# A two-layer relational graph network on one core: the first stage's work dealt out anew between the engines

## What was changed

- `xt_lo` is computed on VectorE straight from PSUM, with no copy `xt`; GpSimd no longer does it.
- The sums of fours of `prod` move from one VectorE reduction to two GpSimd additions (`add_halves`, `add_pairs`).
- The bias of layer 2 is no longer a matmul of ones by rows, but a ScalarE copy into the bank `ZB` (`seed_z`), twice in each group. The bias of layer 1 stays with ScalarE, written as a copy of a broadcast column.
- `ht_hi` and `ht_lo` have two buffers, `zg` has three.
- The normalisation of group g goes one step later, in two halves; so does the edge sum on TensorE (`late`). The loop body has 12 groups for 4. The index work on GpSimd is spread a little differently.

```diff
...
-A_IT = (SINGLE - A_PRO) // 4
-A_END = A_PRO + 4 * A_IT
+A_UN = 12
+A_IT = (SINGLE - A_PRO) // A_UN
+A_END = A_PRO + A_UN * A_IT
...
-        ht_hi, ht_lo = (sb(s, [P, 2, G], F32R) for s in ("ht_hi", "ht_lo"))
+        ht_hi, ht_lo = (sb(s, [P, 2, 2, G], F32R) for s in ("ht_hi", "ht_lo"))
...
-        zg = sb("zg", [P, 2, 4, D])
-        xt = sb("xt", [P, 2, G])
+        zg = sb("zg", [P, 3, 4, D])
...
# GpSimd
-            def low_x(g, k, m=P):
-
-                b = g.at % 2
-                pool.wait_ge(xt_copied, g.times(2, 1 + k))
-                nc.gpsimd.tensor_tensor(xt_lo[:, b, k, 0:4 * m], xt[:, k, 0:4 * m],
-                                        xt_hi[:, b, k, 0:4 * m].bitcast(F32), ALU.subtract).then_inc(xt_split, 1)
+            def add_halves(n):
+
+                four = prod[:, n.at % 2, :].rearrange("p (k i) -> p k i", i=4)
+                pool.wait_ge(ea.prod, n.at + 1)
+                nc.gpsimd.tensor_tensor(four[:, :, 0:2], four[:, :, 0:2], four[:, :, 2:4],
+                                        ALU.add).then_inc(ea.half, 1)
+
+            def add_pairs(n):
+
+                b = n.at % 2
+                four = prod[:, b, :].rearrange("p (o b i) -> p o b i", o=4, i=4)
+                pool.wait_ge(ea.half, n.at + 1)
+                if n.at >= 2:
+                    pool.wait_ge(ea.agg, n.at - 1)
+                nc.gpsimd.tensor_tensor(msg[:, b, :].rearrange("p (b o) -> p o b", o=4), four[:, :, :, 0],
+                                        four[:, :, :, 1], ALU.add).then_inc(ea.red, 1)
...
             for k in range(NG + 1):
...
-                if not past(g3):
-                    low_x(g3, 0, size(g3))
-                    low_x(g3, 1, size(g3))
                 for n in ns:
+                    add_halves(Idx(n))
                     if n + A_LEAD < NCH:
                         src_gather(Idx(n + A_LEAD))
-                while slots_done < min(2 * NCH, 2 * (k + 1) if k < SINGLE else 2 * SINGLE + 4 * (k + 1 - SINGLE)):
+                    add_pairs(Idx(n))
+                while slots_done < min(2 * NCH, 2 * (k + 1) + (k + 1) // 6):
...
# ScalarE
-            def xt_copy(g, k, m=P):
+            def high_x(g, k, m=P):
...
-                nc.scalar.copy(xt[:, k, 0:4 * m], psum[:, XT[k], 0:4 * m])
                 nc.scalar.copy(xt_hi[:, b, k, 0:4 * m], psum[:, XT[k], 0:4 * m]).then_inc(xt_copied, 1)
+            def seed_z(g, q, m=P):
+
+                if q or g.at > 0:
+                    act.wait_ge(z_added, g.times(2, q))
+                else:
+                    act.wait_ge(opened, 3)
+                nc.scalar.copy(psum[0:m, ZB, :].rearrange("p (a d) -> p a d", a=2),
+                               b2_seed[0:m, :].unsqueeze(1).broadcast_to([m, 2, D])).then_inc(z_seeded, 1)
...
-            def step(g, ns):
+            def step(g, ns, late):
+                if not past(g1):
+                    seed(g1, 1, size(g1))
+                if g.at > 0:
+                    deviation(before, size(before))
+                seed_z(g, 1, size(g))
                 if not past(g1):
                     relu(g1, 0, size(g1))
-                if ns:
-                    carry_rows(ns[0])
+                if g.at > 0:
+                    normalise(before, 0, size(before))
+                for n in late[0:1]:
+                    carry_rows(n)
+                if g.at > 0:
+                    normalise(before, 1, size(before))
                 if not past(g1):
                     relu(g1, 1, size(g1))
+                    seed_z(g1, 0, size(g1))
+                for n in late[0:1]:
+                    aggregate_copy(n)
                 if not past(g2):
                     seed(g2, 0, size(g2))
-                if ns:
-                    aggregate_copy(ns[0])
-                if not past(g2):
-                    seed(g2, 1, size(g2))
-                deviation(g, size(g))
...
                 if not past(g3):
-                    xt_copy(g3, 0, size(g3))
-                    xt_copy(g3, 1, size(g3))
-                if len(ns) > 1:
-                    carry_rows(ns[1])
-                normalise(g, size(g))
+                    high_x(g3, 0, size(g3))
+                    high_x(g3, 1, size(g3))
...
# VectorE
+            def low_x(g, k, m=P):
+
+                b = g.at % 2
+                dve.wait_ge(xt_copied, g.times(2, 1 + k))
+                if g.at >= 2:
+                    dve.wait_ge(h_done, g.times(2, -2))
+                nc.vector.tensor_tensor(xt_lo[:, b, k, 0:4 * m], psum[:, XT[k], 0:4 * m],
+                                        xt_hi[:, b, k, 0:4 * m].bitcast(F32), ALU.subtract).then_inc(xt_split, 1)
...
-            def step(g, ns):
+            def step(g, ns, late):
                 add_x(g, 0, size(g))
-                if ns:
-                    chunk_messages(ns[0])
-                    sum_messages(ea, ns[0])
-                add_x(g, 1, size(g))
+                if g.at > 0:
+                    inverse(before, size(before))
+                statistics(g, 0, size(g))
+                if g.at > 0:
+                    scaled_mean(before, size(before))
+                if not past(g2):
+                    low_x(g2, 0, size(g2))
+                    low_x(g2, 1, size(g2))
                 if more:
                     low_h(g1, 0, size(g1))
-                statistics(g, 0, size(g))
+                add_x(g, 1, size(g))
+                for n in ns[0:1]:
+                    chunk_messages(n)
                 if more:
                     low_h(g1, 1, size(g1))
...
                 statistics(g, 1, size(g))
...
                 before_moments(g)
                 moments(g, size(g))
...
-                scales(g, size(g))
...
# TensorE
             def layer2(g, q, m=P):
 
-                pe.wait_ge(h_split, g.times(2, 2))
-                if g.at > 0 or q > 0:
-                    pe.wait_ge(z_added, g.times(2, q))
-                nc.tensor.matmul(psum[0:m, ZB, :], ones_r[:, 0:m], b2_rows[:, :, :].rearrange("p a d -> p (a d)"),
-                                 start=True, stop=False)
-                for a in range(2):
-                    t = 2 * q + a
-                    for j in range(2):
+                b = g.at % 2
+                pe.wait_ge(z_seeded, g.times(2, 1 + q))
+                for j in range(2):
+                    pe.wait_ge(h_split, g.times(2, 1 + j))
+                    for a in range(2):
+                        t = 2 * q + a
...
-            def step(g, ns):
+            def step(g, ns, late):
                 g1, g3 = g.plus(1), g.plus(3)
                 if not past(g1):
                     layer1(g1, 0, size(g1))
+                for n in ns[0:1]:
+                    chunk_weights(n)
                 layer2(g, 1, size(g))
                 if not past(g1):
                     layer1(g1, 1, size(g1))
-                if ns:
-                    next_weights(ns[0])
-                    aggregate(ns[0])
+                for n in late[0:1]:
+                    aggregate(n)
                 if not past(g3):
                     transpose_x(g3, 0, size(g3))
                     transpose_x(g3, 1, size(g3))
...
                 if not past(g1):
                     layer2(g1, 0, size(g1))
...
```

More of the change, by code:

```diff
@@ L70, with __init__ @@
 class Idx:
-    def __init__(self, at, i=None, by=4):
+    def __init__(self, at, i=None, by=A_UN):
         self.at, self.i, self.by = at, i, by
@@ L259, in __init__ @@
                 self.prod = sem(f"{ph}_prod")
+                self.half = sem(f"{ph}_half")
                 self.red = sem(f"{ph}_red")
@@ L271, in program @@
                                     "y"))
-        LD_CONST, LD_LATE = 4 * 16, 9 * 16
+        LD_CONST, LD_LATE = 6 * 16, 7 * 16
         def col(tensor, n):
@@ L333, in y_store @@
                 sp.wait_ge(y_done, g.times(1, 1))
-                sp.dma_start(group(y, g.n) if m == P else tail(y), zg[0:m, g.at % 2]).then_inc(y_out[g.at % 2], 16)
+                sp.dma_start(group(y, g.n) if m == P else tail(y), zg[0:m, g.at % 3]).then_inc(y_out[g.at % 3], 16)
             def x_load(g, m=P):
@@ L360, in step @@
                     x_load(g4, size(g4))
+                for n in late:
+                    agg_store(n)
                 if g.i is None and g.at == NG + 1 - ALONE:
-                    agg_store(Idx(NCH - 1))
                     first_loads()
@@ L456, in _ @@
             p_slots(sp, ((0, later_loads),))
-            sp.wait_ge(y_out[0], 16 * ((NG + 2) // 2))
-            sp.wait_ge(y_out[1], 16 * ((NG + 1) // 2))
+            for r in range(3):
+                sp.wait_ge(y_out[r], 16 * ((NG - r) // 3 + 1))
             for r in range(8):
@@ L528, in _ @@
             pool.wait_ge(order_ready, 1)
-            for k in range(2):
-                low_x(Idx(k), 0)
-                low_x(Idx(k), 1)
             def column(table, n):
@@ L623, in _ @@
                 if k == SCATTER_LAG:
-                    pool.wait_ge(y_out[0], 16 * ((NG + 2) // 2))
```

(122 more changed lines are left out.)

84 lines of the change are left out of this document (32 added, 52 removed).

## What the kernel has to compute

```python
def rgcn_layer(x, src, dst, edge_type, W, root, bias):
    out = x @ root + bias                       # x: [100000, 256], root: [256, 256]
    for r in range(16):                         # 25000 edges, sorted by dst
        mask = (edge_type == r)
        s = segment_sum(x[src] * mask[:, None], dst, N)
        h = s / maximum(segment_sum(mask, dst, N), 1)[:, None]
        out += einsum('nbi,bio->nbo', h.reshape(N, 64, 4), W[r]).reshape(N, 256)
    return out

h = relu(rgcn_layer(x, src, dst, edge_type, W1, root1, bias1))
y = layernorm(x + rgcn_layer(h, src, dst, edge_type, W2, root2, bias2))
```

## Baseline

| What | Value |
|---|---|
| Time of the profiled execution / its span | 2555.01 us / 2553.1 us |
| TensorE matmul (PE) busy, whole span | 2411.3 us, 94% |
| VectorE (DVE) busy, whole span | 2318.2 us, 91% |
| ScalarE (ACT) busy, whole span | 1806.3 us, 71% |
| GpSimd (POOL) busy, whole span | 1742.9 us, 68% |
| Granted TensorE clock, most slices | full speed (2.4 GHz) |
| ScalarE, 800 to 1200 us: copy `xt` from PSUM, L652, 128x512 | 100 times, 583 ns each |
| ScalarE, 800 to 1200 us: relu, L641, 128x512 | 101 times, 598 ns each |
| GpSimd, 800 to 1200 us: `xt_lo` by subtraction, L520, 128x512 | 101 times, 1294 ns each |

### One profiled run, no edit

How to read it: one execution, slowest core, us unless ns; L and a number is a source line. 1 busy time by engine, 2 the same in 40 slices (tenths; PEclk the granted TensorE clock), 3 DMA queues, 4 the chain that set the end, 5 groups by cost and what they waited for, 6 DMA issues and landing times.

```text
span 2553.1 us, 53977 instructions
## 1 busy us (share of the span) xinstructions
PE 2411.3 (94%) x14252; PEld 2025.2 (79%) x14252; DVE 2318.2 (91%) x5410; ACT 1806.3 (71%) x3962; POOL 1742.9 (68%) x1606
## 2 busy tenths in 40 slices
PE   1699999999999999999999999789999999999997
PEld 1488888888888788888888887568888888888886
DVE  6799999999998899999999998669999999999998
ACT  0488989998988899889998987545444444444444
POOL 3476777777777677776777776547777777777775
PEclk9899999999999999999999999899999999999999
DMA  6397666555666755666555655345555555554442
GB/s 115 96 254 220 188 183 190 184 181 187 185 184 178 170 182 181 189 184 189 184 181 184 187 185 166 119 127 153 152 150 151 148 148 147 147 147 142 136 126 60
DMA packets 229635, 419.88 MB, mean 164 GB/s; under 512 B 48628, under 2 KB 153204, under 8 KB 229308
## 3 DMA queue, kind: packets, MB, share of 16 engines
q1 hardware_dynamic: 177516, 323.17, 37.2%
q0 software_dynamic: 51200, 94.10, 18.1%
q10 hardware_dynamic: 864, 2.01, 0.6%
HBM read 248.41 MB, written 181.85 MB: 169 GB/s over the span
## 4 chain that ended last, share of the span: by engine, by line
DVE 28%; issue 27%; ACT 20%; PE 20%; DMA 2%; DVEq 1%; ACTq 1%; SPq 0%; POOLq 0%; POOL 0%
DVE st_d L818 10%; PE psum L1261 7%; ACT zg L669 7%; ACT xt_hi L653 6%; PE psum L1294 4%; DVE work L979 3%; ACT ht_hi L641 3%; ACT xt L652 3%; DVE mv_d L829 2%; DVE work L985 2%; PE psum L1285 2%; PE psum L1149 2%; DVE work L966 1%; DVE zg L807 1%; DVE ht_lo L797 1%
## 5 line engine op out<-in xcount | busy, mean ns | idle before, releaser
L520 POOL TENSOR_TENSOR xt_lo<-xt,xt_hi 128x512 fp32r<-128x512 f32 x392 | 510.8, 1323 | 336.5 <-ACT xt_hi L653 336.5
L979 DVE SCALAR_TENSOR_TENSOR work<-work,psum 128x1024 f32<-128x1024 f32 x400 | 486.1, 1215 | 11.7 <-issue 10.8
L985 DVE TENSOR_REDUCE work<-work 128x256 f32<-128x1024 f32 x400 | 486.3, 1216 | 7.0
L1138 PE MATMUL psum<-root_hi,ht_lo 128*128 128x256 f32 x1568 | 437.1, 279 | 0.0
L1138 PE MATMUL psum<-root_lo,ht_hi 128*128 128x256 f32 x1568 | 437.0, 279 | 0.0
L1138 PE MATMUL psum<-root_hi,ht_hi 128*128 128x256 f32 x1568 | 436.8, 279 | 0.0
L669 ACT ACTIVATE zg<-zg,nb_d,rs_d 128x256 f32<-128x256 f32 (+1 forms) x784 | 410.1, 613 | 1.3 <-DVE nb_d L837 1.3
L1261 PE MATMUL psum<-root_sb,work 128*128 128x256 f32 x1600 | 380.5, 381 | 4.3 <-ACT work L749 4.3
L807 DVE TENSOR_TENSOR zg<-psum,xg 128x512 f32<-128x512 f32 x392 | 269.9, 689 | 93.8 <-PE psum L1138 74.2
L641 ACT ACTIVATE ht_hi<-psum 128x512 fp32r<-128x512 f32 x392 | 233.9, 597 | 136.1 <-PE psum L1122 88.4
L1261 PEld LDWEIGHTS psum<-root_sb,work 128*128 128x128 f32 x1600 | 289.7, 191 | 35.9 <-ACT work L749 4.6
(11 more groups left out here) (122 smaller groups left out, 5256.2 us busy)
## 6 DMA issues: line engine op xcount, KB each, us to landing
xg<-in_x SPq DMA_DIRECT2D x195, 512.0 KB, 5.6
out_y<-zg SPq DMA_DIRECT2D x195, 512.0 KB
src_rows<-work SPq DMA_DIRECT2D x200, 128.0 KB, 4.2
agg<-work SPq DMA_DIRECT2D x200, 128.0 KB
work<-src_rows SPq DMA_DIRECT2D x200, 128.0 KB, 2.1
work<-agg SPq DMA_DIRECT2D x200, 128.0 KB, 2.1
trow<-typ_slots SPq DMA_DIRECT2D x16, 600.0 KB, 5.4
work<-in_x,src_sb POOLq DMA_INDIRECT x200, 5.4
```

Source lines behind the costliest of these rows:

```text
L520: nc.gpsimd.tensor_tensor(xt_lo[:, b, k, 0:4 * m], xt[:, k, 0:4 * m], xt_hi[:, b, k, 0:4 * m].bitcast(F32), ALU.subtract).then_inc(xt_spli ...
L979: nc.vector.scalar_tensor_tensor(out_ap, four, scalar, w_ap, op, ALU.mult).then_inc(e.prod, 1)
L985: nc.vector.tensor_reduce(msg[:, b, :].rearrange("p (b o) -> p o b", o=4), prod[:, b, :].rearrange("p (o b i) -> p o b i", o=4, i=4), AX.X ...
L1138: last = nc.tensor.matmul(psum[0:m, ZB, a * D:(a + 1) * D], part[:, j, t * m:(t + 1) * m], root[:, j, :], start=False, stop=(a == 1 and j ...
```

## On the chip

The edit hardly moved the run time (-0.43%).

The changed kernel takes 2545.54 us (median of 6 runs, 2543.83 to 2547.25); the kernel before, in runs beside it, 2556.82 us. The ratio is 0.9957, with a 95% interval of 0.9944 to 0.9969: 11 us, where about 68 were forecast. The profiled execution has a span of 2544.3 us, 8.8 us less than before.

What follows compares the result with a forecast made beforehand. TensorE, VectorE and ScalarE would be nearly level at 7.2 to 7.4 us a group, with a hand-over chain through ScalarE setting about 7.55 us. The sum 2556 - 50 - 15 - 3 gave about 2488 us, range 2452 to 2528 us.

Steps and rivals of the forecast that it cites:

- about 7.55 us a group, 0.27 us less than now: First stage: the longest chain sets a group's period, down from 7.82 us; over some 190 groups, 50 us saved.
- the chain behind it: First stage: ScalarE's seed 0.69 us, TensorE's layers 2 and 1 about 2.8, ScalarE's work about 3.8, semaphores some 0.2.
- one of the three: First stage: TensorE, VectorE and ScalarE all end a group's work between 7.2 and 7.4 us, then hand-overs count.
- The forecast's 15 us for the third buffer of z: First stage: most waits for the output's store, 10.9 us in 400 us, go; perhaps 15 us saved over the stage.
- The forecast's 3 us for the groups with two chunks: Seven first-stage groups with two chunks: their reductions leave VectorE, which gains a few us, summed as 3 us.
- The way to the slower side that was named: Halves of z: ScalarE, nearly full, comes 0.5 us late once a group; period 8.05 us, time about 2600 us.

## Afterwards

### Why the prediction was wrong

The period forecast for a group held and the total failed, because a cost that the change also brought was never priced.

- The main cause: the change makes the first stage's loop 12 groups long for 4, and VectorE's part of the longer body, 379 instructions, lies across four pieces of 128 in its list. At each of 13 jumps back it waited for its own instructions, 2.6 to 8.7 us and 50.7 us in all. The group behind was slow in 12 of the 13 passes, 8.8 to 10.0 us for 7.5, some 21 us in all: TensorE had stood idle for 2.3 to 8.4 us, and its granted clock over the next 8 us was 0.53 to 0.79; in the one pass where it stayed at 1.00, behind 2.8 us of idle time, the group took 7.53 us. Together that is some 72 of the 73 us by which the loop was longer than the same groups written out. With the loop written out the changed kernel took 2474.6 us; with the body trimmed by 13 instructions and moved until it touched three pieces, 2470.1 us; with the same trimmed body left where it touches four, 2537.0 us. The stalls with what follows them therefore cost about 70 us. The other side shows it too: the kernel before with 12 groups a pass took 2551.9 us, and 2614.5 us once 90 idle instructions had moved its body into a fourth piece.
- The Trainium skill, Runtime: NRT & Kernel Launch, Instruction fetch mechanics, says that a taken branch to instructions that are no longer held "forces a DMA fetch of the target page before execution can continue". By that rule a stall at the jump was to be expected, and the traces agree: in 250 us the loops that stall had 14 or 15 instruction packets, and the loops that don't had 1 or 2. The same section has engines other than TensorE hold 32 KiB in two blocks of 16 KiB, 256 instructions; here the packets had 8192 bytes, and the changed kernel with 140 idle instructions ahead of its loop, which then lies inside two blocks of 256 counted from the start of the list, stalled all the same (2545.6 us). No other place for the limits of such blocks fits all seven loops that were run either. The measurement decides: of pieces of 128, three were held through a jump, four were not.
- The step that failed is "about 7.55 us a group, 0.27 us less than now. Over some 190 groups that is 50 us". The period was right, 7.52 us measured with the loop written out, and so was the chain behind it: ScalarE's seed of z's second half at 1104.75 us, TensorE's matmuls, the relu behind them at 1108.67, the next such seed at 1112.26. (The chain's terms as forecast add up to 7.49 us and not 7.55.) From 1000 to 1500 us TensorE was busy for 499.8 us and VectorE waited for 0.9 us, so the runs don't single out one of the three as the limit. The multiplication was wrong: it took the loop for free, and the 12-group stretch came out at 95.5 us, not at 90.3 as without the loop, against 93.65 before. Without the stalls the 168 groups of the loop would have given 44.7 us. The diff had the number 12 in it, and the forecast gave it no price.
- The forecast's 15 us for the third buffer of z did not come. The waits for the output's store did go, but 13.0 of their 13.6 us stood in one disturbed stretch between 700 and 900 us, where in the changed kernel TensorE waits for loads of x instead. The 24 groups from 76 on took 196.6 us before and 190.5 us in the changed kernel without a loop; against twice 93.65 and twice 90.3 us that is an excess of 9 and 10 us. Why this stretch is slow in every kernel was not looked into.
- The forecast's 3 us for the groups with two chunks were 34 us: from group 186 to 195 it takes 81.5 us for 115.7. The reason given, that their reductions leave VectorE, was not the main one. In the kernel before, TensorE waited 3.8 us on average in each of them for a copy that stood in ScalarE's list behind a wait for row statistics. Moving that one copy ahead, with all reductions left on VectorE, took the kernel before to 2529.7 us: 19.5 us less of TensorE's waits for it, and a granted clock of 1.00 from 1580 to 1660 us where it had been 0.83. This gain is why the change still came out ahead.
- That the changed kernel without the stalls, 2474.6 us, would have been inside the forecast's range is in part luck: the 15 us that did not come and the 31 us too little for the groups with two chunks pull in opposite directions.
- Nothing was forecast for the first 16 groups. VectorE starts them 3.4 us earlier, probably as it has fewer biases to prepare, and then takes 8.35 us a group for 8.02, since its list is the longest there (it was busy for 122.6 of 124 us). The two cancel: group 16 starts at 234.9 us for 235.1.
- The way to the slower side that was named, ScalarE coming late to the seed of z, has the right row, since TensorE's new wait names that copy, and the wrong cause. ScalarE was itself waiting for VectorE, and in the changed kernel with its body trimmed and moved, without the stall, TensorE's wait for it is 6.1 us from 150 to 1520 us, where it was 52.0 us from 150 to 1590 us.

Put together by the profiled executions: start to group 16 -0.3 us, groups 16 to 185 +28, groups 186 to 194 -34, the rest -2.3, in all -8.8 us.

### What to carry to other kernels

Price a change of a loop's length like any other line of the diff: count each engine's instructions in the body, and look for instruction packets in the DMA view and for idle time marked "issue" at the first instruction of a pass. If they are there, write the loop out, shorten the body, or move it; on VectorE here a body had to stay within three pieces of 128 instructions. Where one engine waits for a small copy, look at what stands ahead of that copy in its engine's list, since moving one line was worth 28 us. And a wait is followed until a row names nobody.

### What the runs showed of the hardware beyond that

- For instructions that flow in a straight line no cost was seen: with the loop written out 16 packets on q14 came in 250 us beside 14 of 16 KiB on another instruction queue, and 133 of 168 groups took 7.52 or 7.53 us.
- TensorE's and ScalarE's bodies of 12 groups made no such stall at the jump: in the stall that ended at 1015.84 us TensorE had gone on to the next pass's first matmuls at 1012.45 us, 3.4 us ahead of VectorE. That the extra packets on q14 are VectorE's is inferred from this and from the places of the seven loops in its list.
- The wait at the jump was 3.1 to 3.4 us in most passes of the changed kernel and 8.7 us at 820 us, in a slice (763 to 827 us) where the page gives a DMA share of 0.8. That the load on the DMA engines makes it longer is a guess: in the kernel before with 12 groups a pass, moved by 90 instructions, it was 4.6 us at 823 us, and 4.2 to 4.4 us at four other jumps.
- VectorE's 128x128 operation for the edge sum's matrix (L984), which reads and writes SBUF alone, took 625 ns in the median where it had taken 320. It now runs beside a gather issued by GpSimd. In three places it ended 0.13 to 0.15 us after that instruction ended, and in a fourth, begun 0.1 us before the gather's end, it took 320 ns. Operations that read PSUM kept their length: 1208 ns for the products, 684 ns for the addition. The Trainium skill, SBUF — State Buffer, SBUF: two separate sides, has VectorE and GpSimd share one pair of ports under an exclusive lock, so that the later one waits, for a VectorE operation with two SBUF inputs against a GpSimd one that reads SBUF. Those rows agree in that the operation ended only behind the gather, but not with a wait to the very end of the gather's record, since it then still took 0.13 to 0.15 us and not its own 0.32.

Of the gather beside L984, two rows of the changed kernel's timeline:

```profile
1004.04 1.01 POOL L521 DMA_INDIRECT work<-in_x,src_sb  x1
...
1004.58 0.62 DVE L984 SCALAR_TENSOR_TENSOR work<-iota_sb,start_sb,inv_sb 128x128 f32<-128x128 f32 x1
```
